# GpSimd takes over two more cross rotations, cross exponentials stay in PSUM, and three stages are reordered

## The edit

Outset: three more warming products at the start; the combination of the first maxima moves ahead of a weight split on DVE; the transposition of these maxima moves one step later on PE; the first bias addition on POOL moves from pair 0 into the outset. Pair 0: the scans of pair 1 and the projections of pair 2 change places, and so do two additions and maxima. Second norm: rows and statistics of the second half are made between the steps of the first, the keys' rotation moves ahead of the second half's split, the value product is cut in two, the second bias addition too. Cross-attention: of the rotations 0, 1 and 2, which DVE made, 1 and 2 go to POOL (multiplication by the cosine stays on DVE); the exponentials are written back to the PSUM bank of the scores, the sums are taken there, and the division writes them to SBUF. The scores of pair t now wait for the division of pair t-2, where they waited for its exponentials.

```diff
-WARM_START = (28, 2)
-EARLY_ROPES = 3
+WARM_START = (31, 2)
+EARLY_ROPES = 1
...
-                    if t == -1 and step == 5:
+                    if t == -1 and step == 6:
                         turn_top(0)
...
-                if not t:
-                    scan(1, 1)
                 job(t, 1)
                 if more:
-                    scan(t + 1, 2)
+                    scan(t + 1, 2 if t else 1)
                 scores(t, 1)
                 if more:
-                    scan(t + 1, 3)
+                    scan(t + 1, 3 if t else 2)
                 job(t, 2)
+                if not t:
+                    scan(1, 3)
...
             for t in range(HALF_FIRST):
                 queries(t, 0)
             pe.wait_ge(*s.wvc_in.at(0))
-            context_product(7, m.wvc).then_inc(s.cv_mm.sem, 1)
+            context_product(7, m.wvc, 0)
             turn_half(1)
-            pe.wait_ge(*s.cv_rows.at(0))
-            pe.wait_ge(*s.ck_read.at(0))
-            turn_context_rows(6, m.c_vt).then_inc(s.cv_turned.sem, 1)
+            context_product(7, m.wvc, 1).then_inc(s.cv_mm.sem, 1)
             def cross_score(t):
                 pe.wait_ge(*rotated(t))
-                if s.x_exp.due(t - 2):
-                    pe.wait_ge(*s.x_exp.at(t - 2))
+                if s.x_norm.due(t - 2):
+                    pe.wait_ge(*s.x_norm.at(t - 2))
...
             modulate_half(0)
+            modulate_half(1)
             act.wait_ge(*s.cv_mm.at(0))
             copy(m.c_vt[:], bank(7)).then_inc(s.cv_rows.sem, 1)
-            modulate_half(1)
...
-                            last = nc.scalar.activation(cp_buf(t)[:, qt, h], cross_scores(t)[:, qt, h], ACT.Exp,
+                            last = nc.scalar.activation(cross_scores(t)[:, qt, h], cross_scores(t)[:, qt, h], ACT.Exp,
...
+                    if step == 4 and t == -1:
+                        combine(0)
                     if step == 4 and real(t + 3):
                         low_qk(t + 3)
-                    if step == 4 and t == -1:
-                        combine(0)
...
-            for g in range(2):
-                half_statistics(g)
-                half_normalised(g)
-                half_columns(g)
+            new_row(0, 0)
+            new_row(0, 1)
+            half_moments(0)
+            half_normalised(0)
+            new_row(0, 2)
+            half_columns(0)
+            new_row(0, 3)
+            half_moments(1)
+            half_normalised(1)
...
                 tensor(diagonal(m.c_keys, h), m.c_z[HEADS[h]], m.c_z_sw[HEADS[h]], ALU.add).then_inc(s.ck_rope.sem, 1)
+            half_columns(1)
...
-                    nc.vector.tensor_reduce(by_row(m.s_sum[n % 2]), segments(cp_buf(n)), AX.X, ALU.add).then_inc(s.x_total.sem, 1)
+                    nc.vector.tensor_reduce(by_row(m.s_sum[n % 2]), segments(cross_scores(n)), AX.X, ALU.add).then_inc(s.x_total.sem, 1)
...
-                    tensor(segments(cp_buf(n)), segments(cp_buf(n)), spread(m.s_sum[n % 2]), ALU.mult).then_inc(s.x_norm.sem, 1)
+                    if s.p_turned.due(n - P_BUFS):
+                        dve.wait_ge(*s.p_turned.at(n - P_BUFS))
+                    tensor(segments(cp_buf(n)), segments(cross_scores(n)), spread(m.s_sum[n % 2]), ALU.mult).then_inc(s.x_norm.sem, 1)
...
-                    if t == 0 and step == 0:
+                    if t == -1 and step == 0:
                         pool.wait_ge(*s.bias_in.at(0))
                         pool.wait_ge(*s.ln_xn.at(0))
+                        pool.wait_ge(*s.rope.at(0))
                         tensor(m.x[:], m.x[:], rows(m.bo1), ALU.add).then_inc(s.x_bias.sem, 1)
...
+            tensor(m.x[:, 0:2], m.x[:, 0:2], rows(m.bo2, 2), ALU.add).then_inc(s.x_bias.sem, 1)
...
-            tensor(m.x[:], m.x[:], rows(m.bo2), ALU.add).then_inc(s.x_bias.sem, 1)
+            pool.wait_ge(*s.half_low.at(1))
+            tensor(m.x[:, 2:4], m.x[:, 2:4], rows(m.bo2, 2), ALU.add).then_inc(s.x_bias.sem, 1)
```

More of the change, by code:

```diff
@@ L369, in _ @@
             sp.wait_ge(*s.pv.at(HP - 1, 2))
-            sp.dma_start(m.wo2[:], io["ca_wo"].rearrange("(h p) d -> p h d", p=P)).then_inc(s.wo2_in.sem, 16)
             for tile, name in ((m.bo2, "ca_bo"), (m.b2, "ff_b2")):
                 sp.dma_start(tile[:], io[name].partition_broadcast(P)).then_inc(s.late_bias_in.sem, 16)
+            sp.dma_start(m.wo2[:], io["ca_wo"].rearrange("(h p) d -> p h d", p=P)).then_inc(s.wo2_in.sem, 16)
             sp.wait_ge(*s.pv.at(HP - 1))
@@ L635, in _, with context_product @@
             pe.wait_ge(*s.o_lo.at(HP - 3))
[L637 to L642, removed]
+            def context_product(n, weights, k):
+                for half in range(2):
+                    mm = nc.tensor.matmul(bank(n)[HEADS[half]], m.c_y[0:KW[k], k, HEADS[half]],
+                                          weights[0:KW[k], k, half * HALF:(half + 1) * HALF], start=(k == 0), stop=(k == 1))
                 return mm
@@ L684, in _ @@
             pe.wait_ge(*s.o_read.at(HP - 1))
-            context_product(6, m.wkc).then_inc(s.ck_mm.sem, 1)
+            context_product(6, m.wkc, 0)
+            context_product(6, m.wkc, 1).then_inc(s.ck_mm.sem, 1)
             pe.wait_ge(*s.o_lo.at(HP - 1))
             output((0, 1), (HP - 2, HP - 1))
-            output((2,), range(HP - 2))
+            output((2,), range(HP))
             pe.wait_ge(*s.ck_rows.at(0))
             turn_context_rows(6, m.c_kt).then_inc(s.ck_turned.sem, 1)
-            output((3,), range(HP // 2 - 1))
             turn_half(0)
-            output((2,), (HP - 2, HP - 1))
-            output((3,), range(HP // 2 - 1, HP))
+            output((3,), range(HP))
             for t in range(HALF_FIRST):
@@ L750, in _ @@
                     queries(t + AHEAD, 1)
+                if t + AHEAD == 1:
+                    pe.wait_ge(*s.cv_rows.at(0))
+                    pe.wait_ge(*s.ck_read.at(0))
+                    turn_context_rows(6, m.c_vt).then_inc(s.cv_turned.sem, 1)
                 if t + AHEAD in folds:
@@ L1011, in _ @@
                     act.wait_ge(*s.x_max.at(t))
-                    if s.p_turned.due(t - P_BUFS):
-                        act.wait_ge(*s.p_turned.at(t - P_BUFS))
                     for qt in range(QT):
                         for h in range(2):
-                            last = nc.scalar.activation(cp_buf(t)[:, qt, h], cross_scores(t)[:, qt, h], ACT.Exp,
+                            last = nc.scalar.activation(cross_scores(t)[:, qt, h], cross_scores(t)[:, qt, h], ACT.Exp,
                                                         bias=m.s_max[t % 2][:, qt, h:h + 1])
@@ L1246, in _ @@
                 top(t + 1, 0)
+                if not t:
+                    add(0, 1)
                 top(t + 1, 1)
@@ L1249, in _ @@
                     add(t - 1, KT - 1)
-                if rotates:
+                top(t + 1, 2)
+                if t and rotates:
                     add(t, 1)
-                top(t + 1, 2)
                 if not rotates:
@@ L1299, in _, with new_row, half_moments @@
             low_outputs(HP - 1)
-            def half_statistics(g):
-                r, a = divmod(g, 2)
[L1304 to L1309, removed]
+            def new_row(r, j):
+                if j == 0:
+                    dve.wait_ge(*s.x_bias.at(2 * r))
+                dve.wait_ge(*s.out_mm.at(r, j + 1))
+                tensor(m.x[:, j], acc(r, j), m.x[:, j], ALU.add).then_inc(s.x_new.sem, 1)
+                row_statistics(2 + r, j)
+            def half_moments(g):
+                r, a = divmod(g, 2)
                 for j in half_tiles(a):
@@ L1340, in low_w2, with rotate_cosine @@
                 tensor(m.w2_lo[:, rows], m.w2_raw[:, rows], as_f32(m.w2_hi[:, rows]), ALU.subtract).then_inc(s.w2_lo.sem, 1)
-            def rotate(n):
+            def rotate_cosine(n):
                 u = n % Z_BUFS
@@ L1348, in rotate, with rotate_early @@
                 tensor(m.cq[n % Q_BUFS][:], m.cz[u][:], m.cos[:, 0:HALF], ALU.mult).then_inc(s.q_cos.sem, 1)
+            def rotate_early(n):
+                u = n % Z_BUFS
                 if n < EARLY_ROPES:
@@ L1386, in _ @@
                     dve.wait_ge(*s.x_recip.at(n))
-                    tensor(segments(cp_buf(n)), segments(cp_buf(n)), spread(m.s_sum[n % 2]), ALU.mult).then_inc(s.x_norm.sem, 1)
-                for n in rotate_at.get(t, (t + ROPE_AHEAD,)):
-                    if real(n):
-                        rotate(n)
+                    if s.p_turned.due(n - P_BUFS):
+                        dve.wait_ge(*s.p_turned.at(n - P_BUFS))
+                    tensor(segments(cp_buf(n)), segments(cross_scores(n)), spread(m.s_sum[n % 2]), ALU.mult).then_inc(s.x_norm.sem, 1)
+                rotated_now = [n for n in rotate_at.get(t, (t + ROPE_AHEAD,)) if real(n)]
+                for n in rotated_now:
+                    rotate_cosine(n)
+                for n in rotated_now:
+                    rotate_early(n)
             def low_hidden(n):
@@ L1402, in _ @@
```

(19 more changed lines are left out.)

## The computation

```python
D, H, DH, MID, DC, MULT = 256, 16, 64, 1024, 192, 4

def _attn(xq, ctx, wq, wkv, wo, bo):
    q = _heads(xq @ wq)
    k, v = jnp.split(ctx @ wkv, 2, axis=-1)
    q, k = _rope(q, ...), _rope(_heads(k), ...)
    a = jax.nn.softmax(jnp.einsum('bhnd,bhmd->bhnm', q, k) * DH ** (-0.5), axis=-1)
    o = jnp.einsum('bhnm,bhmd->bhnd', a, _heads(v))
    return o.transpose(0, 2, 1, 3).reshape(..., MID) @ wo + bo

attn_in = _adaln(x, cond, ln1_w, ln1_b, ...)
x = _attn(attn_in, attn_in, sa_wq, sa_wkv, sa_wo, sa_bo) + x
cross_in = _adaln(x, cond, ln1_w, ln1_b, ...)
x = _attn(cross_in, _ln(context, ca_lnc_w, ca_lnc_b), ca_wq, ca_wkv, ca_wo, ca_bo) + x
ffn_in = _adaln(x, cond, ln2_w, ln2_b, ...)
x = gelu(ffn_in @ ff_w1 + ff_b1) @ ff_w2 + ff_b2 + x
```

## Where the time went without the edit

| | before |
|---|---|
| time, median of 3 runs | 345.16 us (345.0 to 345.77) |
| profiled execution's own time | 345.55 us |
| its span, slowest core (of 339.6 to 343.8 us) | 343.8 us |
| PE busy in the span | 326.0 us (95%) |
| DVE busy in the span | 262.4 us (76%) |
| ACT busy in the span | 176.4 us (51%) |
| POOL busy in the span | 169.8 us (49%) |

### One profiled run, no edit

How to read it: one execution, slowest core, us unless ns; L and a number is a source line. 1 busy time by engine, 2 the same in 40 slices (tenths; PEclk the granted TensorE clock), 3 DMA queues, 4 the chain that set the end, 5 groups by cost and what they waited for, 6 DMA issues and landing times.

```text
span 343.8 us, 4858 instructions; the slowest of 8 cores (339.6 to 343.8 us)
## 1 busy us (share of the span) xinstructions
PE 326.0 (95%) x1771; PEld 197.0 (57%) x1771; DVE 262.4 (76%) x355; ACT 176.4 (51%) x298; POOL 169.8 (49%) x121
## 2 busy tenths in 40 slices
PE   8889998899899999999999899899999989899996
PEld 6758765444534543544445434343369668777996
DVE  2577778678787897996996996759966688987752
ACT  1344633554544555545555455568421458773763
POOL 0114224279769679679579588680102145601210
PEclk9999998999999999999999999999999999999999
DMA  6962011041151141111211100800075031000000
GB/s 188 234 234 92 31 61 32 31 158 42 46 184 33 62 184 33 61 63 34 83 41 33 67 26 8 269 3 31 1 166 173 16 128 71 34 0 2 0 33 31
DMA packets 15635, 25.94 MB, mean 75 GB/s; under 512 B 4462, under 2 KB 8686, under 8 KB 15228
## 3 DMA queue, kind: packets, MB, share of 16 engines
q1 hardware_dynamic: 15324, 25.56, 23.2%
q10 hardware_dynamic: 288, 0.07, 0.1%
HBM read 16.40 MB, written 0.58 MB: 49 GB/s over the span
## 4 chain that ended last, share of the span: by engine, by line
PE 54%; POOL 18%; DVE 9%; issue 8%; DMA 7%; ACT 2%; SPq 1%; POOLq 0%; DVEq 0%; ACTq 0%
POOL sums L1425 13%; PE banks L494 9%; PE banks L481 8%; PE banks L431 5%; PE banks L447 4%; POOL z_swap L1425 4%; DMA wv_raw<-in_w_v 4%; PE banks L541 3%; PE banks L783 3%; PE banks L796 3%; PE banks L462 3%; PE banks L738 3%; PE banks L476 2%; DVE maxima L1153 2%; PE banks L677 2%
## 5 line engine op out<-in xcount | busy, mean ns | idle before, releaser
L1425 POOL TENSOR_TENSOR sums<-sums,probs 128x512 f32<-128x512 f32 x70 | 100.6, 1457 | 7.9 <-DVE sums L1054 3.7
L1153 DVE TENSOR_REDUCE maxima<-banks 128x2 f32<-128x1024 f32 x64 | 77.9, 1221 | 25.9 <-PE banks L462 25.8
L882 ACT ACTIVATE probs<-banks 128x1024 f32<-128x1024 f32 x64 | 63.0, 1022 | 55.1 <-PE banks L481 54.5
L1425 POOL TENSOR_TENSOR z_swap<-z_swap,sin 128x512 f32<-128x512 f32 x24 | 40.4, 1697 | 56.1 <-DMA z_swap<-z 56.1
L494 PE MATMUL banks<-probs,values 128*64 128x512 f32 x256 | 61.5, 600 | 0.0
L481 PE MATMUL banks<-turned 64*128 64x512 f32 x256 | 60.1, 588 | 0.0
L462 PE MATMUL banks<-k_hi,q_hi 64*128 64x512 f32 x128 | 36.6, 576 | 5.4 <-DVE maxima L1153 5.2
L481 PEld LDWEIGHTS banks<-turned 64*128 64x128 f32 x256 | 24.3, 185 | 18.0 <-issue 15.3
L494 PEld LDWEIGHTS banks<-probs,values 128*64 128x64 f32 x256 | 16.4, 136 | 31.3 <-issue 28.4
L462 PEld LDWEIGHTS banks<-k_hi,q_hi 64*128 64x128 f32 x128 | 11.8, 184 | 38.8 <-DVE maxima L1153 23.5
L1425 POOL TENSOR_TENSOR ln_rstd<-ln_var_eps,minus_half 128x2 f32<-128x2 f32 (+1 forms) x6 | 5.3, 886 | 50.0 <-DVE ln_var_eps L1315 31.6
(11 more groups left out here) (160 smaller groups left out, 612.3 us busy)
## 6 DMA issues: line engine op xcount, KB each, us to landing
z_swap<-z SPq DMA_DIRECT2D x16, 256.0 KB, 2.4
wqk_raw<-in_w_qk SPq DMA_DIRECT2D x8, 256.0 KB, 2.6
z_swap<-z SPq DMA_DIRECT2D x16, 128.0 KB, 2.0
w_raw<-in_ff_w SPq DMA_DIRECT2D x2, 1024.0 KB, 9.2
cross_z_swap<-cross_z SPq DMA_DIRECT2D x16, 128.0 KB, 2.1
divisor<-inv_d SPq DMA_DIRECT2D x14, 128.0 KB, 2.9
gate_weights<-in_gate_w SPq DMA_DIRECT2D x2, 512.0 KB, 8.9
wv_raw<-in_w_v SPq DMA_DIRECT2D x2, 512.0 KB, 11.0
```

Source lines behind the costliest of these rows:

```text
L882: nc.scalar.activation(m.probs[n % PROBS][:].rearrange("p h n -> p (h n)"), banks[:, 2 * (kt % 2):2 * (kt % 2) + 2].rearrange("p h n -> p ...
L1153: nc.vector.tensor_reduce(m.maxima[:, :, qt, half:half + 1], banks[:, scan_banks(p, n):scan_banks(p, n) + 2], AX.X, ALU.max) \
L1425: tensor = lambda out_, a, b, op: nc.gpsimd.tensor_tensor(out_, a, b, op)
```

## Forecast, written ahead of the run

PE, busy 95% of the span, was taken to bound the kernel, so gains come only where it idles. From 345.2 us, 3.0 gained at the outset and 1.4 lost in cross-attention gave 343.6 us, between 341.4 and 346.0.

## Timing with the edit

Slower: a run takes 0.99% more time than it did.

| | before | after |
|---|---|---|
| time, median | 345.17 us (12 runs) | 349.69 us (12 runs, 346.4 to 368.42) |
| ratio to before | | 1.0099, 95% interval 1.0073 to 1.0126 |
| profiled execution's own time | 345.55 us | 350.19 us |
| its span, slowest core | 343.8 us | 348.4 us |
| spans of its eight cores | 339.6 to 343.8 us | 341.3 to 348.4 us |

The kernel became slower by 1%, where 343.6 us had been forecast. In some runs, two of the twelve after among them (366.53 and 368.42 us), pairs of cores were granted about 0.81 of the TensorE clock for some 160 us; such runs are left out of the ratios and such cores out of the spans, so three experiments are read from the spans of their other cores. Over the other ten runs the median after is 348.78 us.

The account below looks back on a forecast made before the run.

Parts of the forecast that it names:

- Outset and pair 0: Outset and pair 0: two PE waits, 1.7 and 1.3 us, filled with necessary work; 3.0 us gained and kept by later pairs.
- The 1.7 us for the first maxima: Outset: PE's wait of 1.7 us for the first maxima should be filled with work it must do anyway.
- The wait of 1.3 us for a scan in pair 0: Early in pair 0: PE's 1.3 us wait for the maximum of pair 1's second scan should be filled.
- The first cross score: Start of cross-attention: first score about 1.5 us earlier, as PE's wait of 1.36 us ahead of it goes.
- The fourth score losing this start again: Cross-attention: the score at 289.79 also waits for sum, reciprocal and division, about 1.55 us more, giving the start back.
- The ring of 3.45 us a pair: Cross-attention: score 1.06, maximum to division's end 2.23, hand-overs 0.15 us; four pairs take 13.8 instead of 12.4, 1.4 lost.
- The sum: Whole kernel: 345.2 us before, less 3.0 gained, plus 1.4 lost, gives 343.6 us.
- Divisions of 0.69 us while GpSimd rotates: Cross-attention on DVE: divisions of 1.72 us expected at 0.69, since they read PSUM; saving already in the ring.
- That TensorE has work without a gap behind the last score: After the last cross score: PE has work without a gap and passes the delay on.
- The extra warming products: Outset: they end before the value weights land, and cost nothing.
- The way to slower that was named: Three ring divisions stay 1.72 us (+3.1 us), outset gains only 1.7: 348.0 us; chance of slower overall 0.17.

## Looking back

### Why the prediction was wrong

The main cause: the exponentials stay in the PSUM bank of the scores until they are divided, so the scores of pair t wait for the division of pair t-2, where they waited for its exponentials. On VectorE that division stands behind the maximum of pair t-1, which needs the scores of pair t-1. So score, maximum, sum, division and next score follow one another in a ring of TensorE and VectorE, and from the first to the last cross score this costs 4.3 us (28.0 instead of 23.7). Put into the kernel before by itself, this part made it slower by a ratio of 1.0179 (1.0154 to 1.0205), with the clock at 1.00 on all eight cores through the cross scores; changing only the wait, with the exponentials left in SBUF, gave 1.0124 (1.0080 to 1.0168). Taken out of the kernel after, it lowered the span of a typical core (the median of the cores with a granted clock of 0.98 or more over the run) from 343.7 to 339.8 us.

The steps that failed are two terms of the sum: the ring over the last four pairs, put at 1.4 us and measured at 2.6, and a fall of TensorE's clock behind the new pause, which had no term and cost 1.5 to 1.6 us on five of the eight cores of the profile. The outset's gain was put too high as well, 3.0 us against 2.3.

Point by point:

- Outset and pair 0, forecast at 3.0 us gained: right in kind, somewhat smaller. As means over the eight cores of each profile, the first scores of self-attention came at 56.6 us instead of 58.3, and the product that makes the context's keys, behind the pairs, at 250.52 instead of 252.86, so 2.3 us. Alone, this part lowered a typical core's span by 2.6 us. The 1.7 us for the first maxima came in full. The wait of 1.3 us for a scan in pair 0 is gone, but on core 0 the waits for later scans rose from 2.8 to 4.7 us, and the pairs as a whole became only 0.6 us shorter.
- The first cross score, forecast 1.5 us earlier: right on five of the eight cores, where it came 21.9 us behind the keys' product instead of 23.5. On the other three it took 22.3, 25.0 and 28.6 us; the last two are those of the second loss below.
- The fourth score losing this start again: right. It came 5.37 us behind the third instead of 3.77, 1.6 us more where 1.55 had been forecast.
- The ring of 3.45 us a pair, forecast to lose 1.4 us over the last four pairs: right in kind and in its pace, too small in its sum. The pairs took 3.69, 4.24, 3.56 and 3.57 us, 15.06 together against 12.43 on core 0 of before, so 2.6 us. Only the last two run at the ring's pace. The first stands behind no wait: TensorE's own work took as long before (3.70 us). In the second, VectorE's sum waited 0.65 us for the exponentials, which stood on ScalarE behind a copy that had waited 0.70 us for TensorE; ScalarE was not in the sum.
- The sum: on a core that keeps its clock and meets no late transfer it comes to -2.3 - 1.6 + 1.6 + 2.6 = +0.3 us, not -1.6. The spans of cores with 0.999 of the clock or more agree: median 341.8 us after, 341.3 and 341.6 before.
- What the sum had no term for is the clock. Of the cores with 0.98 of the clock or more, 31 of 92 kept 0.999 of it after, 88 of 152 before; with the ring taken out of the kernel after, 18 of 20 kept it. In the profile five cores fell to half the clock right behind the pause of 2.4 us ahead of the fourth score. The Trainium skill, "TensorE: Matmul & The Clock Gate", section "What's actually happening", states that the array runs at half its clock when it has been idle and is released by activity. This trace agrees for core 1, whose clock was 0.50 at 286 us; on core 0 the same pause of 2.37 us passed with the clock at 1.00, so a pause of this length makes the fall possible and does not settle it. The slowest core of a run, which sets the time, was at 347.0 us (median) after, at 343.5 and 344.5 before: 2.5 to 3.5 us more, where the cores that kept their clock differ by 0.2 to 0.5. That the falls make up this rest is argued from these counts: no run took the falls out of the kernel after and left the ring.
- Divisions of 0.69 us while GpSimd rotates: right. On core 0 all eight took 0.69 us reading PSUM; reading SBUF, with the same wait, three took 1.72, 0.95 and 1.16. The Trainium skill, "SBUF — State Buffer", section "Who interferes with whom", says that a VectorE instruction with two SBUF inputs contends with a GpSimd instruction that reads SBUF, and one with at most one such input, outside the two-port modes, does not; both numbers agree. It gained nothing that shows, because the ring, not VectorE's load, set the pace.
- That TensorE has work without a gap behind the last score, and passes the delay on: right. From it to the first product of the feed-forward layer it was 14.6 us before and after on core 0, so the ring's loss went through to the end. The extra warming products were not measured by themselves.
- The way to slower that was named, long divisions in the ring and a smaller gain of the outset, is not the one that came: the divisions were short. That its 348.0 us lies near the measured time is luck.

A second loss was not foreseen and is not the main cause. On the slowest core of the profile the norm's second half waited 4.0 us on GpSimd behind a late transfer of the rotated keys, and on the second slowest 1.2 us. With that order turned round the wait was 0.4 us, and the kernel still stood at 1.0115 (1.0076 to 1.0153). Why the transfers of that core were late was not tried. The change also issues two bias loads ahead of the cross output weights in the same queue, where before they stood behind them; what this does to the transfers was not tried either.

### What to carry to other kernels

A buffer that is kept longer moves the point at which its next writer may start, and with two buffers this can close a ring through several engines, as here, where the work that frees one bank stands behind work on the other in VectorE's program. Before such a move, write out the ring in the order of each engine's program, with every engine that can hold it up, and compare its period with the pace that the busiest engine has now. Where the time is that of the slowest of several cores, a new pause of TensorE can cost more than its length: price a fall of the clock behind it, on some of the cores.

### What the runs showed of the hardware

The fall of the clock behind a pause was there before the change as well, in the outset, behind the wait of 1.7 us for the first maxima. Windows of 2 us on core 1 of the kernel before (from and to, length, TensorE busy and instructions, granted clock, DMA share, GB/s):

```profile
52.00:54.00 2.00, 0.34 (x4) 1.00 0.00 0
54.00:56.00 2.00, 2.00 (x7) 0.54 0.50 139
56.00:58.00 2.00, 2.00 (x6) 0.60 0.00 0
```

Core 0 waited 1.6 us there and stayed at 1.00. On core 1 the scores came 6.3 us behind the transposition of the maxima, on cores 0 and 2 to 7 4.7. Over the profiles, the pause of 1.6 to 1.7 us in the outset was followed by a fall on 6 of 24 cores (the kernel before, and the same with the exponentials in PSUM or the wait alone changed), and the pause of 2.4 us in cross-attention on 9 of 16 (the kernel after, and the same with the norm's order turned round). With the waits for divisions put into the kernel before, the longest pause in the cross scores was 1.6 to 2.1 us, and none of 16 cores fell there. The change took the pause in the outset away and put a longer one into cross-attention: the chance of a fall moved with it.

The transfers of weights differed much between cores of one run of the kernel after: the cross output weights took 8.8 us on core 4 and 15.4 on core 6, the last weights 11.8 and 18.3, and the small transfer of the keys behind them 2.0 and 5.0.
